# Attention steps taken two pairs at a time, four score banks, queries in the banks of turned rows

## The diff under test

The step loop runs over two pairs at a time on every engine. PE's order in a group is: scores of s, turns of s-3, scores of s+1, a filler, turns of s-2, outputs of s-6 and s-5, queries of s+4 and s+5, a filler, values of s-4 and s-3. Scores have four banks, one for each head of two pairs. The bank `q_ps` is gone: queries are written into the two banks of turned rows, and one ACT instruction and one DVE instruction split those of two pairs. Fillers of even steps use the bank of values, those of odd steps the first bank of scores. Probabilities, minima and sums have six slots in place of four; one reciprocal serves both heads of a pair. The table of fillers and the list of the ending are made anew. The diff, cut to its core:

```diff
-CUT = PAIRS + 2
+CUT = PAIRS + 4
 PLAN = {
...
 }
 def score_bank(s, j):
-    return (2 * (s % STEPS) + j) % SCORE_BANKS
+    return 2 * (s % 2) + j
...
-        probs = sb("probs", [P, 4, RT, S])
+        probs = sb("probs", [P, 2 * SLOTS, RT, S])
...
-        scores = ctx.enter_context(nc.psum_tensor("scores", [P, SCORE_BANKS, RT, S], F32))
+        scores = ctx.enter_context(nc.psum_tensor("scores", [P, 4, RT, S], F32))
...
-        q_ps = ctx.enter_context(nc.psum_tensor("q_ps", [P, 2, S], F32))
...
         def filler_bank(seg, f):
-            late = seg.plan is LAST and seg.step_of(f) > STEPS and f[1] == B - 1
-            return att[:, :] if late else flat(turned[:, 1])
+            step = seg.step_of(f)
+            if seg.plan is LAST and step in AT.values():
+                return att[:, :] if f[1] == B - 1 else flat(turned[:, 1])
+            return att[:, :] if first_of_two(step) else flat(scores[:, 0])
# tensor engine
 def pair_scores(seg, s):
-                wait(pe, exp_done, seg.pair(s) * 2 - heads_of_others(s))
+                wait(pe, exp_done, 2 * seg.pair(s) - 2)
+                if first_of_two(s):
+                    wait(pe, proj_taken, seg.taken(seg.plan.values(), s))
...
-            def queries(seg, s, bank=q_ps, free=None):
+            def queries(seg, s, start=None):
-                wait(pe, q_taken, seg.pair(s) if free is None else free)
+                bank = turned[:, s % 2] if start is None else start_q[start]
+                if start is None:
+                    wait(pe, turned_taken[s % 2], seg.pair(s) - LEAD - 1 - s % 2)
...
 def pair_turn(seg, s, j):
-                    upto = AT.get("turn %d" % s, s + 1) if seg.plan is LAST else s + 1
-                    wait(pe, proj_taken, seg.taken(seg.plan.values(), upto))
+                    if not first_of_two(s):
+                        pe.wait_ge(q_taken, min(seg.pair(s) + 7, LAYERS * STEPS))
...
             def steps(seg, final=False):
-                for s in seg.steps:
+                for s in seg.steps[::2]:
...
+                    pair_scores(seg, s)
...
+                    if early:
+                        pair_turn(seg, s - 3, 0)
+                        pair_turn(seg, s - 3, 1)
...
+                    pair_scores(seg, s + 1)
+                    fill(seg, s)
                     if had:
-                        pair_turn(seg, s - 1, 0)
-                        pair_turn(seg, s - 1, 1)
-                    pair_scores(seg, s + 1)
+                        pair_turn(seg, s - 2, 0)
+                        pair_turn(seg, s - 2, 1)
+                    if attended:
+                        output(seg, s - 6)
+                        output(seg, s - 5)
                     if asked:
                         queries(seg, s + LEAD)
-                    fill(seg, s)
-                    if first_of_two(s):
-                        if attended:
-                            output(seg, s - 4)
-                            output(seg, s - 3)
-                    else:
-                        if valued:
-                            pair_values(seg, s - 3)
-                            pair_values(seg, s - 2)
+                        queries(seg, s + LEAD + 1)
+                    fill(seg, s + 1)
+                    if valued:
+                        pair_values(seg, s - 4)
+                        pair_values(seg, s - 3)
# scalar engine
-            def take_q(seg, s, bank=q_ps):
-                act.wait_ge(q_ready, seg.pair(s) + 1)
+            def take_q(seg, s):
+                act.wait_ge(q_ready, seg.pair(s) + 2)
                 n = 1 if s % STEPS >= SELF else 2
-                nc.scalar.activation(q_hi[:, s % 4, 0:n, :], bank[:, 0:n, :], ACT.Copy).then_inc(q_hi_taken, 1)
+                nc.scalar.activation(q_hi[:, s % 4:s % 4 + 2, 0:n, :], turned[:, :, 0:n, :], ACT.Copy
+                                     ).then_inc(q_hi_taken, 2)
...
+                    if attended:
+                        take_atts(seg, s - 6)
+                    if early:
+                        take_turned(seg, s - 3)
+                    exps(seg, s, 0)
+                    evict(seg, s)
+                    if had:
+                        take_turned(seg, s - 2)
+                    exps(seg, s, 1)
+                    if asked:
+                        take_q(seg, s + LEAD)
+                    evict(seg, s + 1)
+                    exps(seg, s + 1, 0)
+                    exps(seg, s + 1, 1)
# vector engine
+                    rows_normal(seg, s - 2)
+                    shift(seg, s, 0)
+                    if early:
+                        take_turned(seg, s - 3)
+                    if had:
+                        invert(seg, s - 1)
+                    shift(seg, s, 1)
+                    if had:
+                        take_turned(seg, s - 2)
+                    evict(seg, s)
+                    shift(seg, s + 1, 0)
+                    sum_up(seg, s)
+                    rows_moments(seg, s)
...
+                    invert(seg, s)
+                    shift(seg, s + 1, 1)
+                    evict(seg, s + 1)
+                    rows_moments(seg, s + 1)
...
+                    rows_variance(seg, s)
+                    if asked:
+                        take_q(seg, s + LEAD)
+                    rows_variance(seg, s + 1)
+                    rows_normal(seg, s - 1)
# gpsimd
-                pool.wait_ge(inv_ready, seg.pair(s) * 2 + j + 1)
+                pool.wait_ge(inv_ready, seg.pair(s) + 1)
```

More of the change, by code:

```diff
@@ L78 @@
 WARM_RANGE = range(STEPS, STEPS + CUT)
-WARM = {STEPS + i: f for i, f in enumerate(
-    [("v", 0, 0), ("v", 0, 1), ("norm_self", 1, 0), ("v", 0, 2), ("v", 0, 3), ("v", 1, 0), ("v", 1, 1)])}
+WARM = {
+    64: ("v", 0, 0), 65: ("v", 0, 1), 66: ("norm_self", 1, 0), 67: ("v", 0, 2), 68: ("v", 0, 3), 69: ("v", 1, 0),
+    70: ("v", 1, 1), 71: ("norm_self", 2, 0), 72: ("v", 1, 2), 73: ("v", 1, 3),
+}
+assert set(WARM) <= set(WARM_RANGE)
 WARM_NORMS = {STEPS + 2: 2, STEPS + 5: 3}
 ENDING = (
[6 rows of a table removed]
[6 rows of a table added]
 )
 AT = {task: STEPS + i for i, task in enumerate(ENDING) if not task.isdigit()}
-LATE = {"fill up 2": ("mlp_up", 2, 1), "fill down 2": ("mlp_down", 2, 0), "norm 3": ("norm_mlp", 3, 0),
+LATE = {"up 2 1": ("mlp_up", 2, 1), "down 2": ("mlp_down", 2, 0), "norm 3": ("norm_mlp", 3, 0),
         "up 3 0": ("mlp_up", 3, 0), "up 3 1": ("mlp_up", 3, 1), "down 3": ("mlp_down", 3, 0)}
-LAST_RANGE = range(CUT, STEPS - 1)
-LAST = {s: f for s, f in PLAN.items() if s in LAST_RANGE and not next_layers(*f) and f not in LATE.values()}
+LAST_RANGE = range(CUT, STEPS)
+LAST = {s: f for s, f in PLAN.items() if s in LAST_RANGE and not next_layers(*f)}
 LAST.update(zip([s for s in LAST_RANGE if s > SELF + 1 and s not in LAST],
@@ L102, with turns_before @@
 LAST.update({AT[task]: f for task, f in LATE.items()})
-OUTS = {PAIRS * (b + 1) + 2 + (SELF if kind == "cross_out" else 0): (kind, b, 0)
+def turns_before(task):
+    return STEPS - 3 + len([n for n in range(STEPS - 3, STEPS) if AT["turn %d" % n] < AT[task]])
+OUTS = {PAIRS * (b + 1) + 4 + (SELF if kind == "cross_out" else 0): (kind, b, 0)
         for kind in ("self_out", "cross_out") for b in range(B)}
 NORMS = 3 * B
-SPLIT_V = 27
+SPLIT_V = 30
 SPLIT_QK = {34 + 3 * i: i for i in range(PAIRS)}
 SPLIT_UP = 22
-SCORE_BANKS = 3
-TURNED_SLOTS = 3
+SLOTS = 3
 def score_bank(s, j):
-    return (2 * (s % STEPS) + j) % SCORE_BANKS
+    return 2 * (s % 2) + j
 def first_of_two(s):
     return s % 2 == 0
-def heads_of_others(s):
-    return 0 if s % STEPS == 0 else 1
 class Segment:
@@ L151, in pair, with slot @@
         return self.layer * STEPS + s
+    def slot(self, s, j):
+        return 2 * (self.pair(s) % SLOTS) + j
     def step_of(self, f):
@@ L184, in rows_ready @@
             return f[1] + 1
-        if f[0] == "norm_self" and f[1] >= 2:
-            return self.norms_before - 3 + f[1]
+        if f[0] == "norm_self" and f[1] == B - 1:
+            return self.norms_before
         source = {"norm_cross": "self_out", "norm_mlp": "cross_out", "norm_self": "mlp_down"}[f[0]]
@@ L476, in _ @@
                 load_attw(sp, l + 1)
-                sp.wait_ge(scores_ready, 2 * seg.pair(75))
+                sp.wait_ge(scores_ready, 2 * seg.pair(79))
                 sp.wait_ge(bias_added, seg.adds_before + NORMS)
@@ L511, in pair_scores @@
                                 mm.then_inc(scores_ready, 1)
-            def queries(seg, s, bank=q_ps, free=None):
+            def queries(seg, s, start=None):
                 layer_s = s % STEPS
                 cross, b, c = layer_s >= SELF, layer_s % SELF // PAIRS, layer_s % PAIRS
-                wait(pe, q_taken, seg.pair(s) if free is None else free)
-                if c == 0 and free is None:
+                bank = turned[:, s % 2] if start is None else start_q[start]
+                if start is None:
+                    wait(pe, turned_taken[s % 2], seg.pair(s) - LEAD - 1 - s % 2)
```

(217 more changed lines are left out.)

98 lines of the change are left out of this document (46 added, 52 removed), and 12 rows, old and new, of the table ENDING.

## The computation

```python
B, S, TD, SD = 4, 256, 128, 64     # batch, rows, channels of x, channels of the context
L, H, D, FF = 6, 16, 64, 512
def step(t, p):
    tn = _ln(t, norm_g, norm_b)
    t = _mha(tn, tn, skv, sq, sow, sob, tgt_mask) + t     # self-attention
    tn = _ln(t, norm_g, norm_b)
    t = _mha(src, tn, ckv, cq, cow, cob, src_mask) + t    # cross-attention
    tn = _ln(t, pg, pb)
    t = t + (jax.nn.relu(tn @ w1 + b1) @ w2 + b2)
# _mha: q, k, v by heads; scores = q k^T / 8; masked; softmax over keys; times v; heads joined; times o_w, + o_b
```

## Baseline

| | |
|---|---|
| median of 3 runs | 1698.83 us (1696.94 to 1699.38) |
| the profiled execution's own time | 1697.41 us |
| its span | 1695.6 us |
| PE busy | 1632.7 us (96%) |
| PE weight load busy | 1323.6 us (78%) |
| DVE busy | 1360.3 us (80%) |
| ACT busy | 1312.7 us (77%) |
| POOL busy | 1005.4 us (59%) |
| granted TensorE clock, mean | 0.997 |

### One profiled run, no edit

The page is one execution under the profiler, slowest core; times in us unless marked ns, Lnnn a source line. Parts: engine busy times, 40 slices in busy tenths (PEclk is TensorE's granted clock), DMA queues, the critical chain, the costliest instruction groups (busy, mean ns, idle before and its releaser), DMA issues. The chain is left out here.

```text
span 1695.6 us, 51509 instructions
## 1 busy us (share of the span) xinstructions
PE 1632.7 (96%) x18680; PEld 1323.6 (78%) x18680; DVE 1360.3 (80%) x5447; ACT 1312.7 (77%) x4347; POOL 1005.4 (59%) x2083
## 2 busy tenths in 40 slices
PE   5999999999999999999999999999999999999986
PEld 4788778888777888787878778888877887877765
DVE  6988878888887788888888878888887788866745
ACT  5778887778887777887777887777787777787864
POOL 4556765546675556676555766555676555645533
PEclk9999999999999999999999999999999999999999
DMA  7100200100200010020010020010020000000000
GB/s 182 50 2 2 53 3 2 44 13 2 54 2 2 2 55 2 8 48 2 3 54 2 2 53 2 3 55 2 3 53 2 2 17 3 2 2 2 2 1 13
DMA packets 53769, 33.93 MB, mean 20 GB/s; under 512 B 21648, under 2 KB 50192, under 8 KB 53520
## 3 DMA queue, kind: packets, MB, share of 16 engines
q1 hardware_dynamic: 53520, 30.64, 6.8%
HBM read 30.11 MB, written 0.52 MB: 18 GB/s over the span
## 5 line engine op out<-in xcount | busy, mean ns | idle before, releaser
L1293 POOL TENSOR_SCALAR probs<-probs,row_inv 128x256 f32<-128x256 f32 x1536 | 713.1, 483 | 563.4 <-DVE row_inv L988 562.2
L813 ACT ACTIVATE probs<-scores,min_u 128x256 f32<-128x256 f32 x1536 | 713.1, 479 | 167.2 <-DVE min_u L978 166.5
L813 ACT ACTIVATION_READ_ACCUMULATOR probs<-scores,min_u 128x1 f32 x1536 | 323.3, 210 | 0.0
L978 DVE CUSTOM_DVE_ANT_0 scores<-scores,neg_self 128x256 f32<-128x256 f32 x768 | 302.3, 455 | 22.1 <-PE scores L508 16.8
L978 DVE CUSTOM_DVE_ANT_0 scores<-scores,neg_cross 128x256 f32<-128x256 f32 x768 | 302.5, 456 | 13.1 <-PE scores L508 10.3
L549 PEld LDWEIGHTS turned<-ident,probs 64*128 64x128 f32 x6144 | 224.7, 138 | 109.8 <-issue 84.7
L832 ACT ACTIVATE q_hi<-q_ps 128x512 fp32r<-128x512 f32 (+1 forms) x382 | 187.6, 491 | 126.7 <-PE q_ps L533 125.5
L549 PE MATMUL turned<-ident,probs 64*128 64x64 f32 x6144 | 274.8, 229 | 9.3 <-DVE v L1021 3.5
L993 DVE COPY probsT<-turned 128x512 f32<-128x512 f32 x384 | 262.0, 682 | 11.7 <-PE turned L549 11.0
L821 ACT ACTIVATE probsT<-turned 128x512 f32<-128x512 f32 x384 | 237.6, 619 | 25.9 <-PE turned L549 23.8
L999 DVE TENSOR_TENSOR q_lo<-q_ps,q_hi 128x512 fp32r<-128x512 f32 (+1 forms) x382 | 210.6, 551 | 56.8 <-ACT q_hi L832 55.6
(11 more groups left out here) (216 smaller groups left out, 3262.0 us busy)
## 6 DMA issues: line engine op xcount, KB each, us to landing
w_qkv<-in_sa_kv SPq DMA_DIRECT2D x12, 512.0 KB, 6.6
w_qkv<-in_sa_q SPq DMA_DIRECT2D x6, 512.0 KB, 5.2
w_o<-in_sa_ow SPq DMA_DIRECT2D x6, 512.0 KB, 4.0
cw<-in_ca_qT SPq DMA_DIRECT2D x6, 512.0 KB, 6.3
cw<-in_ca_ow SPq DMA_DIRECT2D x6, 512.0 KB, 7.0
cw<-in_ca_kvT SPq DMA_DIRECT2D x24, 128.0 KB, 4.6
w_up<-in_ff_w SPq DMA_DIRECT2D x6, 256.0 KB, 2.9
w_down<-in_ff_w SPq DMA_DIRECT2D x6, 256.0 KB, 3.2
```

What stands on the lines that cost most here:

```text
L813: e = nc.scalar.activation(probs[:, slot, r, :], scores[:, score_bank(s, j), r, :], ACT.Exp, bias=min_u[:, slot, r:r + 1], scale=-1.0, acc ...
L978: d = nc.vector.tensor_tensor_reduce(out=scores[:, score_bank(s, j), r, :], in0=scores[:, score_bank(s, j), r, :], in1=neg_cross[:, b, :] ...
L1293: g = nc.gpsimd.tensor_scalar(probs[:, slot, r, :], probs[:, slot, r, :], row_inv[:, slot, r:r + 1], 1.0, ALU.mult, ALU.mult)
```

## Expected

TensorE was taken to bound the kernel, its busy time hiding waits. Gains of 28 and 16 us (44), less 23 and 1, gave 20 us: 1698.83 to 1678 us, 8 times in 10 between 1640 and 1715.

## Timing with the edit

The kernel now needs 2.4% less time.

| | before | after |
|---|---|---|
| median | 1697.88 us (4 runs, 1695.54 to 1699.38) | 1657.24 us (4 runs, 1656.45 to 1659.41) |
| ratio | | 0.9764, 95% interval 0.9747 to 0.9781 |
| profiled execution, its span | 1697.41, 1695.6 us | 1656.45, 1654.7 us |

What follows compares the result with a forecast made beforehand.

Steps and rivals of the forecast that it cites:

- A third of the steps held by a score bank: Scores behind turns wait for the third score bank in 128 of 384 steps, 0.22 us each: 28 us to be had.
- A wait of the turns for GpSimd's scaling: Turns wait for GpSimd's scaling in a third of 192 double steps, 64 x 0.25 us: 16 us to be had.
- The banks of turned rows, shared by three users: Queries and next turns wait for copies and splits in these banks: about 0.12 us in 192 double steps, 23 us lost.
- the feared case: Late copies of turned rows hold queries 0.4 us in each of 192 double steps: 77 us against 44 gained, 1732 us.
- Fewer alternations between scores and queries: In TensorE's order, fewer changes between scores and queries add little; no size given, left outside the sum.
- The ends: The longer pipeline costs perhaps 1 us at its ends.

## Afterwards

### Why the gain was twice the forecast

The main cause of the gain is that PE, which sets the pace, no longer waits for a score bank. A phase here is a run of PE's matmuls of one kind, measured from the last start of the phase before to its own last start; its undisturbed length is the 10th percentile of phases like it; the body is the stretch from pair 16 to pair 368 of 384, in 176 groups of two pairs. In the kernel before, 116 of the body's 352 phases of scores were held by more than 0.04 us, 0.36 us on average, and every one of these started 0.14 us after the end of one of ScalarE's exponentials. Scores stood 42.9 us over their undisturbed length; after the change, 1.4. In one of the held ones the scores start 0.87 us behind the start of the turns where 0.52 is undisturbed, and only 0.15 of it is recorded as idle:

```profile
566.27 0.71 PE L549 MATMUL turned<-ident,probs 64*128 64x64 f32 x16
...
566.79 0.21 ACT L813 ACTIVATION_READ_ACCUMULATOR probs<-scores,min_u 128x1 f32 x1
...
567.14 0.39 PE L508 MATMUL scores<-q_hi 64*128 64x256 f32 x2 [0.15 <-ACT probs L813]
```

Four score banks alone, in the old order of one pair a step (with the outputs' sum over pairs left out to free a bank), took 1674.58 us against 1697.65 for its control with three: 23 of the 40.6 us. The other 17 came with the new order and its table of fillers. Between the four-bank kernel and the changed one the body shrinks from 1445.6 to 1424.0 us; 5 us of that are fewer holds, and 16 are phases that are shorter without any hold. The ends give 4 of it back.

The forecast, term by term:

- *A third of the steps held by a score bank, 0.22 us each, 28 us.* The wait and the third were right (116 of 352). The size was not: it came from one example, and a hold is 0.36 us on average. 41.5 us went. **This term was too small by 13 us.**
- *A wait of the turns for GpSimd's scaling, 0.25 us each, 16 us.* This wait was hardly there. All holds of turns before were 11.9 us, and of the 87 phases of turns that were held by more than 0.04 us only 10, with 1.5 us together, start within 0.3 us of the end of a scaling. The example behind the term was misread: the turns at 706.18 start 0.21 us after GpSimd's end, but 0.10 us after the end of VectorE's copy out of the same banks. 0.10 us is also the distance of the turns from that copy in 51 held phases after the change.

```profile
705.40 0.68 DVE L993 COPY probsT<-turned 128x512 f32<-128x512 f32 x1
...
706.18 0.71 PE L549 MATMUL turned<-ident,probs 64*128 64x64 f32 x16
```

- *The banks of turned rows, shared by three users, give back 23 us.* The place was right: held turns are 29.6 us after the change, and 26 of them are 51 phases that start right behind VectorE's copy of the turns before, as at 690.75 us of the trace after, 0.5 us each. Queries are held 0.6 us in all, so the feared case, late copies that hold them 0.4 us in every group, did not come. What turns lose on balance is 17.7 us, because the 11.9 us of before went with the old order; the forecast had 7 on balance (23 less the 16 of the scaling).
- *Fewer alternations between scores and queries add little and stay outside the sum.* **This step failed.** The undisturbed lengths of the phases fall by 16 us. Twelve matmuls of queries in one phase behind outputs take 1.43 us, where two phases of six behind scores took 0.90 each, and six in cross-attention 0.71 where two of three took 0.55 each: 68 us less in all. Turns behind scores (0.56 us) had followed values (0.80) or outputs (0.70). On the other side scores behind values take 1.01 us in place of 0.71 behind turns, outputs behind turns 1.04 in place of 0.89, and fillers behind scores 0.14 to 0.19 more than behind queries. By these medians two pairs of cross-attention take 0.32 us less without a filler between scores and turns (4.59 in place of 4.91, fillers and values not counted), and such a filler costs about 0.3 more than one behind queries, 0.14 of it in the turns behind it (0.70 in place of 0.56). 145 of the 176 groups have one and save next to nothing; the 31 that have none save, by this estimate, 10 of the 16 us. The forecast looked at none of these lengths.
- *Fillers.* The forecast had no term for them. In the kernel before they used a bank of turned rows and were held 3.9 us, mostly behind ScalarE's copy out of it; in other banks 0.5 us is left.
- *The ends cost 1 us.* The body gains 43.7 us and the kernel 40.6, so they cost 3.

Together: -41.5 (scores) + 17.7 (turns) - 3.9 (fillers and the rest) - 15.9 (lengths) + 3.1 (ends) = -40.5 us, against -28 + 7 + 1 = -20. The lengths that were left out are 16 of the missing gain, the undersized hold 13 and the fillers 4; in the other direction the turns take 11 and the ends 2. That the forecast was not further off is luck in part.

That a change of shape costs by itself is shown: a transpose of 64 rows put between the queries of each group made the kernel 28.6 us slower than a matmul of all 128 rows in the same place, 0.15 us a group. The Trainium skill, TensorEngine Tiling (Array Packing), section Key Properties, says that changing the tiling mode drains TensorE. The trace agrees that such a change takes time, with 0.41 us against 0.26 between the queries on both sides.

The rival by which fewer instructions on ScalarE and VectorE made the gain fell: with the copies of queries and the reciprocals split up again, the changed kernel took 1659.97 us, 2.7 more, though VectorE was busy 25.3 us longer. And the cheaper alternation was no gain that could be had alone: with the cross-attention queries of two pairs together in the old order, three score banks, the kernel took 1719.92 us, 22 slower, while the queries' own phases became 16.8 us shorter. About 9 us of their price moved to the fillers that then followed the scores, and PE reached the turned banks before they were copied out. What stays open: the new order with three score banks was not run, and the table of fillers, made anew with the order, was not tested apart from it; its share of the 17 us is not known.

### What to carry to other kernels

Where one engine is at 96% busy and its durations are modelled, measure distances between starts, by kind of phase and by what stands before it: that shows both hidden holds (lengths that vary) and prices of alternation (lengths that don't). Count both in the forecast, and take the size of a hold from all of them and not from one. A bank added at one hold may return only part of it where the next bank is as tight: here four score banks ended 41 us of held scores, and 20 us came back at the banks of turned rows. A reordering that removes one alternation can move its price to the next phase and take away the cover of another wait, so ask of every phase moved what shape then follows and which copy ran beneath it. Before you charge a wait to one of two near candidates, look at how far behind each of them the waiter starts elsewhere.

### What the runs showed of the hardware

In the stretches read here the granted clock was 1.00, the level of 2.4 GHz. TensorE's phases start later when the shape of the array changes. Turns, 64 rows by 128 columns, start 0.12 us after the last start of scores in the same shape, 0.21 after outputs or fillers of 128 by 128, and 0.31 after values of 128 by 64 (medians). Going to the turns' shape and back for one instruction cost 0.15 us a group.

A single plain f32 matmul of 64 columns, in the same shape of 128 by 128 as its neighbours, between fp32r matmuls, cost 0.18 us a group (31.8 us of body over 176 groups). Its two records start 0.06 us apart. From the last query before it to the second behind it are 0.46 us, where three queries in a row take 0.24; of these 0.22 us, 0.04 came back in shorter holds of the turns. Whether the type of the neighbours has a part in it was not measured apart.

After a wait TensorE starts at a nearly fixed distance from what released it: 0.14 us behind an exponential of ScalarE in all 116 held scores, 0.10 us behind a copy of VectorE in 51 held phases of turns.
